# A second bank for a batch's new rows, an earlier start of the expert blocks, and a context copy moved to GpSimd

### What does this kernel compute?

```python
x = x + tanh(g_xattn) * gelu(layernorm(x) @ ctx.T) @ ctx          # per batch, ctx 750 x 512
xf = layernorm(x)                                                  # 3584 rows x 512
scores = softmax(xf @ gate_w);  top_scores, top_idx = top_k(scores, 2)
for e in experts:                                                  # xs: rows times their score for e, else 0
    h = silu(xs @ w1[e]) * (xs @ w3[e]);  y += h @ w2[e]           # 512 -> 256 -> 512
out = x + tanh(g_ffn) * y
```

### What does the change do?

The first half (t = 0) of a batch's normalised rows is transposed into the bank `H_ps[w]`, in which the second third of the scores has been read by then, and not into `X_ps`; the shared counter of small transposes is split into `xnT_ready` and `xfT_ready`, and each transpose waits for what it overwrites. GpSimd makes the high part of the last third of a context in the steps after the first, where ScalarE made all three. In the last step the block map is made ahead of the first attend's low part, the first two gathers' rows are transposed ahead of the last attend, the route stores of batch B-4 come behind the first gathers, and the weights' split, the table load and the first rows' split are moved forward. Moves within the last steps of VectorE and ScalarE are cut here to their new order.

```diff
@@ GpSimd
+            def ctx_high_third(i, u):
+                hold(pool, attn_part, i * NQ - NQ)
+                c = slice(NC - 2, NC)
+                g.tensor_scalar(ctx_part[u][0][:, c, :], ctx_raw[0:CR, c, :], ctx_s[u][0:CR, NQ - 1:NQ].bitcast(F32), None, ALU.mult).then_inc(ctx_high_last, 1)
...
                 context_scale(i + 1)
                 if later(i, 1):
                     inv_std(mv2, 2, mv2_ready, rstd2_ready, i)
+                if later(i, 1):
+                    ctx_high_third(i + 1, 1 - u)
                 inv_std(mv1, 0, mv1_ready, rstd1_ready, i + 2)
                 if later(i, 3):
                     send_routes(i - 3, 1 - u)
+                if i == B - 2:
+                    number_slots()
...
             batches(pool, step)
-            pool.wait_ge(small_made, B * 4 - 4)
-            g.iota(bidx[:, :], ...)
-            g.iota(landed_at[:, :], ...)
             inv_std(mv2, 2, mv2_ready, rstd2_ready, B - 1)
-            send_routes(B - 4, 0, (0, 1))
             pool.wait_ge(phase2, 1)
...
             for b in range(AHEAD):
                 gather(b, b, 0)
+            send_routes(B - 4, 0, (0, 1))
             exps(B - 3)
@@ ScalarE
-                ctx_high_part(i + 1, w, 2)
+                if not later(i, 1):
+                    ctx_high_part(i + 1, w, 2)
...
-                xnT_high(i * 4 + 2, w, 0)
+                xnT_high(i * 4 + 2, w, 0, H_ps[w])
...  last step, new order of its end
                 split_begin(weight_high, i, u, h)
                 gelu(i, u, 2)
                 xfT_out(i * 4, 0)
                 act.wait_ge(a_ready, B * NQ)
                 a.activation(g_raw[:, 0:1], g_raw[:, 1:2], ACT.Silu).then_inc(tables_loaded, 1)
                 xfT_out(i * 4 + 1, 1)
                 rows_high(0, 0)
@@ VectorE
-                dve.wait_ge(ctx_high, i * NQ + q + 1)
+                dve.wait_ge(*((ctx_high_last, i + 1) if q == NQ - 1 else (ctx_high, i * (NQ - 1) + q + 1)))
...
-                xnT_low(i + 1, i * 4 + 2, w, 0)
+                xnT_low(i + 1, i * 4 + 2, w, 0, H_ps[w])
...  last step, new order
                 residual(i - 1, 1 - u)
                 route_pos(i - 3, 1 - u, (i - 3) // 2)
                 first_map()
                 a_low(i, u, 0)
                 stats2(i - 1)
                 own_matrix(weight_scale, i, u, h)
                 a_low(i, u, 1)
                 norm2(i - 1)
                 split_begin(weight_scale, i, u, h)
                 own_matrix(weight_low, i, u, h)
                 split_begin(weight_low, i, u, h)
                 a_low(i, u, 2)
                 route_scores(i - 3, 1 - u)
                 rows_low(0, 0)
                 route_top(i - 2)
@@ TensorE
-            def rows_norm1(i, idx, t, bank=X_ps):
+            def rows_norm1(i, t, bank):
                 pe.wait_ge(xn_ready, i * 2 + t + 1)
-                small_trans(idx, xn[:, t, :], bank)
+                if later(i, 1) and not t:
+                    pe.wait_ge(a_ready, (i - 1) * NQ + 2)
+                elif later(i, 2):
+                    pe.wait_ge(xfT_ready, i * 2 - 2)
+                small_trans(xn[:, t, :], bank)
...
                 trans_ctx(i + 1, w, 2)
-                rows_norm1(i + 1, i * 4 + 2, 0)
+                rows_norm1(i + 1, 0, H_ps[w])
                 trans_ctx(i + 1, w, 3)
                 attend(i, u, 2, (0,))
-                rows_norm1(i + 1, i * 4 + 3, 1)
+                rows_norm1(i + 1, 1, X_ps)
                 attend(i, u, 2, (1,))
...  last step, new order of its middle and end
                 attend(i, u, 0)
                 split_begin(weight_total, i, u, h)
                 scores(i, u, 2)
                 rows_norm2(i - 1, 0)
                 attend(i, u, 1)
                 rows_norm2(i - 1, 1)
                 for b in range(2):
                     trans_rows(b, b, 0)
                 attend(i, u, 2)
                 rank(i - 2)
```

More of the change, by code:

```diff
@@ L223, in build @@
         factors_ready = sem("factors_ready")
-        ctx_high, ctx_split = sem("ctx_high"), sem("ctx_split")
+        ctx_high, ctx_high_last, ctx_split = sem("ctx_high"), sem("ctx_high_last"), sem("ctx_split")
         a_high, a_split, xn_high = sem("a_high"), sem("a_split"), sem("xn_high")
@@ L231, in build @@
         xn_ready = sem("xn_ready")
-        small_made, small_ready = sem("small_made"), sem("small_ready")
+        small_made = sem("small_made")
+        xnT_ready, xfT_ready = sem("xnT_ready"), sem("xfT_ready")
         x2_ready, xf_ready = sem("x2_ready"), sem("xf_ready")
@@ L460, in context_scale, with number_slots @@
                 scale_from(ctx_max[:, :], all_inv[:, :], all_s[:, :], A_BITS).then_inc(all_scaled, 1)
+            def number_slots():
+                pool.wait_ge(small_made, B * 4 - 4)
+                g.iota(bidx[:, :], pattern=[[1, NBM]], base=0, channel_multiplier=0, allow_small_or_imprecise_dtypes=True).then_inc(blocks_numbered, 1)
+                g.iota(landed_at[:, :], pattern=[[16, NBM // 2 + 1], [0, 2]], base=0, channel_multiplier=0, allow_small_or_imprecise_dtypes=True).then_inc(blocks_numbered, 1)
+            def ctx_high_third(i, u):
+                hold(pool, attn_part, i * NQ - NQ)
+                c = slice(NC - 2, NC)
+                g.tensor_scalar(ctx_part[u][0][:, c, :], ctx_raw[0:CR, c, :], ctx_s[u][0:CR, NQ - 1:NQ].bitcast(F32), None, ALU.mult).then_inc(ctx_high_last, 1)
             def exps(j, halves=(0, 1)):
@@ L508, in _ @@
             batches(pool, step)
-            pool.wait_ge(small_made, B * 4 - 4)
-            g.iota(bidx[:, :], pattern=[[1, NBM]], base=0, channel_multiplier=0, allow_small_or_imprecise_dtypes=True).then_inc(blocks_numbered, 1)
-            g.iota(landed_at[:, :], pattern=[[16, NBM // 2 + 1], [0, 2]], base=0, channel_multiplier=0, allow_small_or_imprecise_dtypes=True).then_inc(blocks_numbered, 1)
             inv_std(mv2, 2, mv2_ready, rstd2_ready, B - 1)
-            send_routes(B - 4, 0, (0, 1))
             pool.wait_ge(phase2, 1)
@@ L618, in ctx_high_part @@
                 c = slice(2 * q, 2 * q + 2)
-                a.activation(ctx_part[u][0][:, c, :], ctx_raw[0:CR, c, :], ACT.Copy, scale=ctx_s[u][0:CR, q:q + 1].bitcast(F32)).then_inc(ctx_high, 1)
+                a.activation(ctx_part[u][0][:, c, :], ctx_raw[0:CR, c, :], ACT.Copy, scale=ctx_s[u][0:CR, q:q + 1].bitcast(F32)).then_inc(*((ctx_high_last, 1) if q == NQ - 1 else (ctx_high, 1)))
             def ctxT_out(i, u, c):
@@ L642, in xfT_out @@
                 act.wait_ge(small_made, idx + 1)
-                a.activation(xfT[:, t, :, :], src[:, 0:KD * TT].rearrange("p (k r) -> p k r", k=KD), ACT.Copy).then_inc(small_ready, 1)
+                a.activation(xfT[:, t, :, :], src[:, 0:KD * TT].rearrange("p (k r) -> p k r", k=KD), ACT.Copy).then_inc(xfT_ready, 1)
             def xnT_high(idx, u, t, bank=X_ps):
@@ L725, in _, with rows_high @@
             batches(act, step)
+            def rows_high(b, u):
+                act.wait_ge(xgT_made, b + 1)
+                a.activation(xgT[u][0], T_ps[u][:, :], ACT.Copy, scale=2.0 ** X_BITS).then_inc(xgT_high, 1)
             def last_step(i, u, h):
@@ L735, in last_step @@
                 split_begin(weight_tot_out, i, u, h)
+                split_begin(weight_high, i, u, h)
                 gelu(i, u, 2)
                 xfT_out(i * 4, 0)
-                split_begin(weight_high, i, u, h)
+                act.wait_ge(a_ready, B * NQ)
+                a.activation(g_raw[:, 0:1], g_raw[:, 1:2], ACT.Silu).then_inc(tables_loaded, 1)
                 xfT_out(i * 4 + 1, 1)
+                rows_high(0, 0)
             last_step(B - 1, 1, (B - 1) // 2)
[L742 to L748, removed]
             def hid_high(b):
@@ L753, in hid_high @@
                 a.activation(hhT[0], bank[6][:, 0:KH * P], ACT.Copy).then_inc(hhT_high, 1)
-            rows_high(0, 0)
             def y_out(b, u, half):
@@ L850, in xnT_low @@
                 high, low = (xnT[u][:, h, :, t * TT:(t + 1) * TT] for h in range(2))
-                v.scalar_tensor_tensor(low, src, 2.0 ** X_BITS, high, ALU.mult, ALU.subtract).then_inc(small_ready, 1)
+                v.scalar_tensor_tensor(low, src, 2.0 ** X_BITS, high, ALU.mult, ALU.subtract).then_inc(xnT_ready, 1)
             def residual(j, u):
@@ L1066, in rest_rows, with rows_low @@
                 land_map(PEEL2, rest)
+            def rows_low(b, u):
+                dve.wait_ge(xgT_high, b + 1)
+                v.scalar_tensor_tensor(xgT[u][1], T_ps[u][:, :], 2.0 ** X_BITS, xgT[u][0], ALU.mult, ALU.subtract).then_inc(xgT_ready, 1)
             def last_step(i, u, h):
@@ L1071, in last_step @@
                 route_pos(i - 3, 1 - u, (i - 3) // 2)
+                first_map()
                 a_low(i, u, 0)
                 stats2(i - 1)
-                first_map()
                 own_matrix(weight_scale, i, u, h)
@@ L1077, in last_step @@
                 norm2(i - 1)
+                split_begin(weight_scale, i, u, h)
```

(69 more changed lines are left out.)

### What does the profiler show before the change?

One profiled execution on the slowest core, in us unless ns is written; L12 is line 12 of the kernel. 1 busy time (PEld: TensorE's weight loads), 2 busy tenths in 40 slices (PEclk: granted clock), 3 DMA queues, 4 the chain that ended last, 5 costly groups with the idle time before them and its releaser, 6 DMA issues.

```text
span 726.2 us, 15833 instructions
## 1 busy us (share of the span) xinstructions
PE 646.7 (89%) x4638; PEld 446.9 (62%) x4639; DVE 419.1 (58%) x1287; ACT 460.6 (63%) x771; POOL 395.2 (54%) x459
## 2 busy tenths in 40 slices
PE   2898999889989999999996998989999999999991
PEld 2777787767877777778874554544555445555450
DVE  2466886778869878788785553453333333333330
ACT  5898997888988799889873243434443444444340
POOL 4431444664666547565565475766555555555552
PEclk9999999999999999999998899999999999999996
DMA  7554566745776657556333465656666666666663
GB/s 206 150 158 152 156 187 109 183 125 169 167 151 157 176 134 195 152 156 187 106 86 70 85 114 88 102 102 110 114 113 108 113 115 112 113 107 109 113 114 56
DMA packets 51380, 94.77 MB, mean 131 GB/s; under 512 B 17024, under 2 KB 25344, under 8 KB 51312
## 3 DMA queue, kind: packets, MB, share of 16 engines
q1 hardware_dynamic: 34096, 60.02, 32.2%
q0 software_dynamic: 16400, 33.89, 26.3%
q10 hardware_dynamic: 816, 0.02, 0.1%
HBM read 61.89 MB, written 32.01 MB: 129 GB/s over the span
## 4 chain that ended last, share of the span: by engine, by line
DMA 20%; PE 19%; issue 4%; DVE 2%; POOL 2%; ACT 2%; another core or an unknown queue 1%; POOLq 1%; DVEq 0%; ACTq 0%
DMA out_rows<-ctx_raw,meta 17%; PE bank L1358 10%; PE bank L1367 5%; DMA ctx_raw<-xf_rows,meta 3%; PE bank L1336 2%; POOL out_rows L534 1%; PE bank L1347 1%; ACT ctx_raw L762 1%; POOLq L530 1%; PE bank L1222 0%; DVE stats L798 0%; PE bank L1210 0%; PE bank L1196 0%; DVE xf L873 0%
## 5 line engine op out<-in xcount | busy, mean ns | idle before, releaser
L1358 PE MATMUL bank<-w,ctxT 128*128 x756 | 175.3, 382 | 0.8 <-DVE ctxT L1128 0.8
L534 POOL DMA_INDIRECT out_rows<-ctx_raw,meta x63 | 100.3, 1592 | 110.8 <-DMA out_rows<-ctx_raw,meta 89.8
L1222 PE MATMUL bank<-ctx_part,a_part 125*112 125x512 f16 x576 | 137.2, 384 | 0.0
L1210 PE MATMUL bank<-xnT,ctxT 128*125 128x224 f16 x1152 | 120.6, 262 | 6.4 <-DVE xnT L851 6.1
L1358 PEld LDWEIGHTS bank<-w,ctxT 128*128 128x128 f16 x756 | 74.4, 98 | 77.5 <-issue 3.6
L1210 PEld LDWEIGHTS bank<-xnT,ctxT 128*125 128x125 f16 x1152 | 112.2, 138 | 7.3 <-DVE xnT L851 6.6
L624 ACT ACTIVATE ctxT<-bank 128x1000 f16<-128x1000 f16 x96 | 94.8, 1009 | 13.7 <-remote 8.8
L773 ACT ACTIVATE ctxT<-bank,cols 128x256 f32<-128x256 f32 x63 | 29.9, 474 | 111.8 <-issue 93.3
L1367 PE MATMUL bank<-w2s,ctxT 128*128 x378 | 93.2, 383 | 5.2 <-DVE ctxT L1133 5.2
L1222 PEld LDWEIGHTS bank<-ctx_part,a_part 125*112 125x112 f16 x576 | 72.2, 132 | 39.8 <-issue 1.7
L482 POOL DMA_INDIRECT route_table<-route,pos_i x64 | 67.3, 1052 | 25.2 <-issue 17.8
(11 more groups left out here) (155 smaller groups left out, 1017.8 us busy)
## 6 DMA issues: line engine op xcount, KB each, us to landing
ctx_raw<-in_ctx SPq DMA_DIRECT2D x48, 448.0 KB
w_raw<-in_L_ffn_w SPq DMA_DIRECT2D x24, 512.0 KB
x<-in_x SPq DMA_DIRECT2D x16, 448.0 KB, 6.0
out_rows<-x SPq DMA_DIRECT2D x16, 448.0 KB, 4.8
xf_rows<-xf SPq DMA_DIRECT2D x16, 448.0 KB
ctx_raw<-in_ctx SPq DMA_DIRECT2D x48, 52.0 KB
meta<-route_table SPq DMA_DIRECT2D x66, 1.0 KB
ctx_raw<-xf_rows,meta POOLq DMA_INDIRECT x66
```

What stands on the lines that cost most here:

```text
L534: g.indirect_dma_start(out=out, out_offset=bass.IndirectOffsetOnAxis(ap=meta[n][:, 0:1], axis=0), in_=y_sb[n % 2], in_offset=None, compute ...
L1210: ins = t_.matmul(dst, ctxT[u][:, hc * KD + k, c * CS:c * CS + CR], xnT[u][:, hx, k, :], start=j == 0, stop=j == KD * len(PARTS) - 1)
L1222: ins = t_.matmul(O_ps[t][0:TT, :], a_part[ha][:, c, t * TT:(t + 1) * TT], ctx_part[u][hc][:, c, :], start=c == 0 and (ha, hc) == PARTS[0] ...
L1358: ins = t_.matmul(H_ps[u][:, :], rows, w, start=m == 0, stop=m == KD * len(PARTS) - 1)
```

### How long did it take before?

| | before |
|---|---|
| median of 3 runs | 721.36 us |
| profiled execution | 727.93 us |
| its span | 726.2 us |
| granted TensorE clock, mean | 0.977 |
| TensorE matmul busy | 646.7 us (89%) |
| VectorE busy | 419.1 us (58%) |
| ScalarE busy | 460.6 us (63%) |
| GpSimd busy | 395.2 us (54%) |

### What did the forecast say?

TensorE was taken to set the pace in the attention steps and to bound the expert blocks, which only shift. 721.4 - 9 (bank) - 5 (handover) gave about 707 us, range 699 to 718.

### Did it help?

Slower: a run takes 0.99% more time than it did.

The change made the kernel slower: 730.01 us against 722.08 us (medians of 10 runs each), a ratio of 1.0099 with a 95% interval of 1.007 to 1.0128. The forecast was 707 us. Ratios and medians here are of executions in the fast state alone, so one slow execution of the fourth experiment (742.64 us) is in neither. So the spans (726.2 and 725.3 us) are not compared as a whole, but stage by stage.

What follows compares the result with a forecast made beforehand.

Steps and rivals of the forecast that it cites:

- the bank's 9 us: Attention steps: another bank for the first half of the normalised rows gains 9 us, half of TensorE's wait.
- the handover's 5 us: Handover to the expert blocks: first gathers issued some 5 us sooner, less about 1 us of waiting; 5 us gained.
- has room for: Attention steps: GpSimd, idle 66.7 us ahead of its variance step, can take the copy from ScalarE.
- 18.8 us wait: Attention: TensorE's row transpose waits for ScalarE to empty the shared bank, 15 steps of 1.25 us; half counted as gain.
- The wait that might arise ahead of the last attend: Handover: the first row transposes, moved ahead of the last attend, may wait there for about 1 us.
- ScalarE's relief: Attention steps: ScalarE loses one 1.14 us copy a step, which shortens its queue a little.
- The way to the other side: Attention: VectorE's traffic stretches GpSimd's copy beyond about 5 us, some 1 us later in 15 steps, about 731 us; slower 0.10.

Runs made afterwards that it cites:

- the fourth experiment: The changed kernel with the context copy back on ScalarE, plus two unread operations in VectorE's program behind the context's factors: 731.0 us, ratio 1.0147 to the kernel before.

### Why was the prediction wrong?

The prediction was 707 us, 2% faster; the kernel became 1% slower, 730 us. The two gains that it counted, the bank's 9 us and the handover's 5 us, held; the third part of the change, the context copy given to GpSimd, was priced at nothing and took more than both.

- **The main cause: GpSimd's copy holds VectorE up, and what VectorE's queue loses, the kernel loses.** The step that failed was that GpSimd, idle for 66.7 us ahead of its variance step, "has room for" the copy, as if that were the whole price. It has the room: it idled 54.4 us ahead of its variance step even with the copy. But the price is paid by VectorE. While the 2.87 us copy runs, a VectorE cast of 4 values a partition takes 1.50 us, not 0.15, an addition on 2 values 1.53 us, not 0.17, and the two operations behind them 0.92 and 0.83 us in the mean, not 0.68 and 0.54. From the context's scale to the low part of the second third VectorE needs 5.4 us with a copy and 3.5 us without in the step read; over the 14 steps with a copy that is 24.3 us more in all. With the copy given back to ScalarE and all the rest of the change kept, the kernel took 701.6 us (ratio 0.978). With a copy that nobody reads added on GpSimd to that kernel it took 725.4 us: 23.8 us for the copy alone, about all that VectorE's queue had lost.
- **A held VectorE queue is enough for the whole loss.** With no copy on GpSimd but 1.94 us of work that nobody reads in VectorE's program at that place, the ratio to the kernel before was 1.0147 (1.009 to 1.0204), against 1.013 (1.0053 to 1.0208) with the unread copy. Behind the held operations stand the second layernorm's rows, the weights' scales, two low parts and the next batch's rows, and TensorE or ScalarE needs each of them: between 60 and 370 us ScalarE's wait for the weights' scales ahead of one kind of weight copy is 31.9 us with the unread copy, 11.8 us without it, and TensorE's wait for ScalarE's copy of the other transposes (60 to 400 us) is 12.0 us, not 0.4 us.
- **The second bank: right.** The prediction counted half of the 18.8 us wait, 9 us. With the rows back in the shared bank and the rest as in the 701.6 us kernel it took 711.7 us, so the bank gives 10.1 us, measured without the copy on GpSimd. That it would be half was assumed, not worked out. The reason for not counting all of it held: TensorE's wait for ScalarE's copy goes from 18.5 to 0.4 us, and TensorE then waits more for VectorE's rows and low part (14.7 us in all, 8.7 + 6.0, not 5.8).
- **The handover: right.** 5 us were counted; the handover alone gave 5.8 us (711.7 against 717.5 us; 3.5 to 8.2 us by its interval), and the stretch from the last batch's first scores to the first expert matmul fell from 26.5 to 20.4 us. The first gather was to be issued some 5 us sooner; counted from the last batch's first scores it came 7.7 us sooner. The wait that might arise ahead of the last attend was put at about 1 us and is 0.63 us.
- **No worth of ScalarE's relief is seen.** With the copy off ScalarE and on GpSimd, ScalarE waited for VectorE instead, 37.7 us for the weights' scales where it waits 31.9 us when it makes its third and GpSimd a copy that nobody reads. That kernel lost the same as the change, within the intervals (1.013 and 1.0099), and its last batch's first scores start 0.4 us from the change's (383.44 and 383.84 us).
- **The way to the other side that the prediction named ended at nearly the right time, 731 us, by luck.** Its mechanism was another: it let VectorE stretch the copy, and asked for over 5 us of it, with 1 us lost in each of 15 steps. The copy took 2.87 us from either source, and it was VectorE that was stretched. Its 731 us comes out as 721.4 - 5 + 15, which leaves the bank no gain, and the bank gave 10.1 us. Nor did the low part of the last third wait: in the step read, it started 5.1 us after the copy's end.

The terms add up to the measured time: 722.1 - 5.8 - 10.1 + 23.8 = 730.0 us. That they meet it to a tenth is luck, for the differences were measured on another chip than the 722.1 us and have intervals of some us each.

The Trainium skill, "SBUF — State Buffer", section "Who interferes with whom", says that GpSimd shares a pair of memory ports with VectorE, that a VectorE copy, cast or `tensor_scalar` in a two-port mode contends with GpSimd, that an operation with two inputs in SBUF contends with a GpSimd operation that reads SBUF, and that whichever issues second is fully blocked until the first ends. This case's trace agrees in that operations of these kinds are held: the cast took 1.50 us, not 0.15, and the `tensor_scalar` on 2 values 1.53 us, not 0.17. The two-input low part of `a` took 1.45 us in the step read, not 0.68, but it may only have stood behind the held `tensor_scalar`; and whether the held operations ran in a two-port mode the trace does not show. It does not show a block for the whole copy: between the two held operations a `tensor_tensor` with two SBUF inputs took 0.16 us in the middle of the copy's 2.87 us. By this rule the copy had a cost on VectorE that its own duration does not tell, and it could have been looked for before the forecast: in the step of the kernel before that begins at 280.6 us, VectorE ran from the context's factors (288.2 us) to 298.6 us with hardly a gap, just where the copy went.

### What carries over to other kernels?

Work that is given to an idle engine is to be priced on the engines it disturbs, not only on the one that runs it: look at what VectorE does at that moment, and whether anything waits at the end of its queue. A change of several parts is to be taken apart before it is thrown away: here two parts were worth 16 us together, and the third took 24 us, on a kernel of some 720 us.

### What did the runs show of the hardware?

- A GpSimd `tensor_scalar` of 1024 float32 elements a partition to float16 took 2.87 us (2865 and 2864 ns in the mean, from a contiguous context and from a repeated row of 128), 2.5 times ScalarE's 1.14 us. VectorE was at work beside it each time; what it takes alone was not measured.
- A VectorE operation on 2 or 4 values a partition took 1.5 us beside such a copy, 0.15 to 0.17 us without. Two in a row were held, about 1.5 us each, and a `tensor_tensor` between them was not. Why the hold falls into two parts is open.
- In the step of the changed kernel at 75.7 us, which has no such small operations, it was the two `tensor_scalar` operations of the second layernorm's rows that were held: 1.75 us for both, not 1.00; they ended 1.0 us before the copy did (75.78 + 1.75 against 75.69 + 2.87).
- Where TensorE had waited 5.8 us for the first gather, the granted clock of the kernel before was 0.65 in the mean from 390 to 400 us and 0.84 from 400 to 410 us, so a part of each stretch was granted at the lower of its two levels (1.2 GHz, not 2.4). After the change, with 0.63 us of the wait left, it was 1.00 in both. What that was worth by itself was not measured.
